# One set of key tiles, narrow maxima gathered four to a bank, and loops written out in a four-stage transformer kernel

## What was changed

- The scores and the maxima read the same key tile. There are two tiles, KB0 and KB1, that alternate by group; both have the rows of ones. The keys of the next group are loaded during the first block of a group, once and not twice.
- The 16 narrow banks of a block become 4: one bank takes the 65 keys for the four query tiles of one head, side by side (260 columns), and one reduction with a strided output takes all four maxima. There are still 64 narrow matmuls, now 16 for one bank, four in succession to the same 32 rows. A block has 116 banks, exactly 4 for each of the 29 steps.
- Each step has a fixed order: scores, two banks of maxima, scores, one bank, values, one bank. The turned output now stands ahead of the second scores of step 2.
- All hardware loops are written out, with waits on constants. The ring of three banks is the same, its order is computed for the whole run.
- Around the start: the rows of ones of KB0 are filled before the last stage is over; VectorE waits for all stores of the parts, and TensorE for the ones in Vg, ahead of the first maxima. Three waits on the copies of V and of the rests are added in stage c. The gathered rows GB lie in attn, and rest lies elsewhere.

```diff
-        KX = sb("KX", [P, G, KEYS], BF16, att)
+        KB1 = sb("KB1", [P, G, KEYS], BF16, att)
...
-        KM = sb("KM", [P, G, KEYS], BF16, att)
+        sb("to_CP", [P, 2048], F32, att)
+        KB0 = sb("KB0", [P, G, KEYS], BF16, att)
         QS = [sb(f"QS{i}", [P, G, QB], BF16, att) for i in range(NQ)]
+        KB = [KB0, KB1]
...
+        WIDE = KEYS // CH
+        SPANS = [(c, t, j) for c in [*range(T // CH, WIDE), *range(T // CH)] for t in range(4) for j in range(G // 2)]
+        for j in range(G // 2):
+            SPANS.insert(16 + 16 * j, (WIDE, None, j))
+        LAST = KEYS - WIDE * CH
+        OPS = len(SPANS)
+        assert OPS == 2 * KT
         LEAD = 4
 
-        def m_ops(kt):
-
-            at = range(M_OPS * (kt + LEAD) // KT, M_OPS * (kt + 1 + LEAD) // KT)
-            return [(1 + n // M_OPS, n % M_OPS) for n in at]
+        def m_op(i, kt, k):
+
+            n = 2 * (kt + LEAD) + k
+            return i + 1 + n // OPS, n % OPS
...
+        for i in range(-2, BLOCKS):
+            for kt in range(NEGATE if i == -2 else 0, KT):
+                for k in range(2):
+                    ahead, n = m_op(i, kt, k)
+                    if 0 <= ahead < BLOCKS:
+                        ring += [("m", ahead, n, 0), ("m", ahead, n, 1)]
+                    if k == 0 and kt == 2 and i >= 1:
+                        ring.append(("out", i - 1, 0, 0))
+                if kt == TURN and 0 <= i + 1 < BLOCKS:
+                    ring.append(("turn", i + 1, 0, 0))
+        ring.append(("out", BLOCKS - 1, 0, 0))
+        place = {slot: n for n, slot in enumerate(ring)}
...
-            group(0, False)
-            with sp.Fori(1, NG - 1) as g:
-                group(g, False)
-            group(NG - 1, True)
+            for i in range(BLOCKS):
+                g, qb = divmod(i, NQ)
+                sp.wait_ge(qk_mm, i * 2 * KT + 1)
+                if i + 2 < BLOCKS:
+                    load_q(i + 2)
+                if i == 0:
+                    sp.wait_ge(ones_ready, 2)
+                if qb == 0 and g + 1 < NG:
+                    for c in [*range(T // CH, NCH), *range(T // CH)]:
+                        load_k(g + 1, c)
+                if i + 1 < BLOCKS:
+                    load_m(i + 1)
...
+            pool.wait_ge(ck_out, 16 * 3)
+            pool.wait_ge(ph["b", "xs_ready"], 1)
+            pool.memset(KB[0][SR:SR + 32, :, :], 1.0).then_inc(ones_ready, 1)
+
+            pool.wait_ge(ones_ready, 1)
             pool.wait_ge(c_p2, NT)
             all_parts_out(pool)
-            pool.wait_ge(ck_out, 16 * 3)
-            pool.memset(KX[SR:SR + 32, :, :], 1.0).then_inc(fill_done, 1)
-            pool.wait_ge(fill_done, 1)
-            pool.memset(Vg[:, :, :, D:2 * D], 1.0).then_inc(fill_done, 1)
+            pool.memset(Vg[:, :, :, D:2 * D], 1.0).then_inc(vones_ready, 1)
...
+            all_parts_out(v)
+
+            def maxima(i, n, half):
+
+                c, t, j = SPANS[n]
+                v.wait_ge(mx_mm, 2 * (i * OPS + n) + half + 1)
+                bank = ring_bank(("m", i, n, half))
+                if t is None:
+                    v.reduce_max(mp[:, 2 * j + half::G, c], bank[:, 0:4 * LAST].rearrange("p (t k) -> p t k", t=4), AX).then_inc(mx_red, 1)
+                else:
+                    v.reduce_max(mp[:, t * G + 2 * j + half, c:c + 1], bank[:, :], AX).then_inc(mx_red, 1)
...
-            pe.sem_inc(pv_mm, PV0)
-
-            def maxima(g, qb, kt, part):
-
-                for k, (ahead, n) in list(enumerate(m_ops(kt)))[part]:
-                    if isinstance(g, int) and not 0 <= g * NQ + qb + ahead < NG * NQ:
-                        continue
-                    c, q = M_ORDER[n]
-                    t, h = divmod(q, G)
-                    gj, qj = g + (qb + ahead) // NQ, (qb + ahead) % NQ
-                    if n == 0:
-                        pe.wait_ge(q_in[qj], 16 * Q_LOADS * (gj + 1))
-                    if q == 0 and qj == 0:
-                        pe.wait_ge(km_in[c], 16 * K_LOADS * (gj + 1))
-                    wait_ring(pe, g, ("m", qb, kt, k))
-                    for n in range(4):
-                        at = t * P + n * QR
-                        ins = pe.matmul(ring_bank(("m", qb, kt, k))[n * QR:n * QR + QR, 0:width(c)], QS[qj][0:SR, h, at:at + QR],
-                                        KM[0:SR, h, c * CH:c * CH + width(c)], start=True, stop=True)
+            pe.wait_ge(c_v, NT)
+
+            def maxima(i, n, halves):
+
+                c, t, j = SPANS[n]
+                g, qb = divmod(i, NQ)
+                if n == 0 and 0 in halves:
+                    pe.wait_ge(q_in[qb], 16 * Q_LOADS * (g + 1))
+                if qb == 0 and 0 in halves:
+                    pe.wait_ge(km_in[c], 16 * K_LOADS * (g + 1))
+                for s in halves:
+                    slot = ("m", i, n, s)
+                    wait_ring(pe, slot)
+                    h = 2 * j + s
+                    bank = ring_bank(slot)
+                    for m in range(4):
+                        out_rows = slice(m * QR, m * QR + QR)
+                        if t is None:
+                            for tt in range(4):
+                                at = tt * P + m * QR
+                                ins = pe.matmul(bank[out_rows, tt * LAST:(tt + 1) * LAST], QS[qb][0:SR, h, at:at + QR],
+                                                KB[g % 2][0:SR, h, c * CH:KEYS], start=True, stop=True)
+                        else:
+                            at = t * P + m * QR
+                            ins = pe.matmul(bank[out_rows, :], QS[qb][0:SR, h, at:at + QR],
+                                            KB[g % 2][0:SR, h, c * CH:c * CH + CH], start=True, stop=True)
                     ins.then_inc(mx_mm, 1)
...
+            pe.wait_ge(vones_ready, 1)
+            for i in range(-2, BLOCKS):
+                if i >= 0:
                     pe.wait_ge(m_in, 16 * (i + 1))
-                    for kt in range(KT):
-                        scores(g, qb, kt, 0)
-                        maxima(g, qb, kt, slice(0, 1))
-                        scores(g, qb, kt, 1)
-                        maxima(g, qb, kt, slice(1, 3))
-                        if kt:
-                            if kt == 1 and behind:
-                                pe.wait_ge(oT_ready, i)
-                            weigh(g, qb, kt - 1)
-                        elif behind:
-                            weigh(g - (qb == 0), (qb - 1) % NQ, KT - 1)
-                        maxima(g, qb, kt, slice(3, None))
-                        if kt == 2 and behind:
-                            wait_ring(pe, g, ("out", qb, 2, 0))
-                            turn_out(i - 1, ring_bank(("out", qb, 2, 0)))
-                        if kt == TURN and follows:
-                            turn_maxima(g, qb)
-
-            group(0)
-            with pe.Fori(1, NG - 1) as g:
-                group(g)
-            group(NG - 1)
-            weigh(NG - 1, NQ - 1, KT - 1)
-            pe.wait_ge(mx_red, NG * NQ * M_OPS)
-            pe.wait_ge(mrow_ready, NG * NQ)
-            pe.wait_ge(norm_done, NG * NQ - 1)
-            turn_out(NG * NQ - 1, mx_ps[0])
-            pe.wait_ge(norm_done, NG * NQ)
-
-
-            run_slots(pe, linear_slot("e", w_pr))
+                for kt in range(NEGATE if i == -2 else 0, KT):
+                    if i >= 0:
+                        scores(i, kt, 0)
+                    ahead, n = m_op(i, kt, 0)
+                    if 0 <= ahead < BLOCKS:
+                        maxima(ahead, n, (0, 1))
+                    if kt == 2 and i >= 1:
+                        turn_out(i - 1)
+                    if i >= 0:
+                        scores(i, kt, 1)
+                    ahead, n = m_op(i, kt, 1)
+                    if 0 <= ahead < BLOCKS:
+                        maxima(ahead, n, (0,))
+                    if i >= 0 and kt:
+                        weigh(i, kt - 1)
+                    elif i >= 1:
+                        weigh(i - 1, KT - 1)
+                    if 0 <= ahead < BLOCKS:
+                        maxima(ahead, n, (1,))
+                    if kt == TURN and 0 <= i + 1 < BLOCKS:
+                        turn_maxima(i + 1)
+            weigh(BLOCKS - 1, KT - 1)
+            pe.wait_ge(mx_red, 2 * BLOCKS * OPS)
+            pe.wait_ge(mrow_ready, BLOCKS)
+            turn_out(BLOCKS - 1)
+            pe.wait_ge(norm_done, BLOCKS)
...
-            with pe.Fori(0, NQ - 1) as b:
-                token_block(b, False)
-            token_block(NQ - 1, True)
+            for b in range(NQ):
+                token_block(b, b == NQ - 1)
```

More of the change, by code:

```diff
@@ L40 @@
 SR = SLOTS * D
+MR = 3
+QR = P // 4
 E, RK, FF = 8, 64, 1024
@@ new lines, in build, with ring_bank, wait_ring @@
+        ring.append(("out", BLOCKS - 1, 0, 0))
+        place = {slot: n for n, slot in enumerate(ring)}
+        def ring_bank(slot):
+            return mx_ps[place[slot] % 3]
+        def wait_ring(pe, slot):
+            at = place[slot] - 3
```

(140 more changed lines are left out.)

229 lines of the change are left out of this document (78 added, 151 removed).

## The computation

```python
qkv = (x @ w_qkv.T).reshape(B, N, 3, H, D).transpose(2, 0, 3, 1, 4)
q, k, v = (qkv[0], qkv[1], qkv[2])
k = jnp.concatenate([extra_k, k], axis=2)
v = jnp.concatenate([extra_v, v], axis=2)
attn = jnp.einsum('bhnd,bhmd->bhnm', q * scale, k).astype(jnp.float32)
attn = jax.nn.softmax(attn, axis=-1).astype(dtype)
out = jnp.einsum('bhnm,bhmd->bhnd', attn, v)
out = out.transpose(0, 2, 1, 3).reshape(B, N, C)
return out @ w_proj.T + b_proj
```

## The kernel as it stood

| what | value |
|---|---|
| times of the kernel, us | 1904.67, 1876.26, 1905.38 (median 1904.67) |
| the profiled execution | 1876.35 us, span 1874.5 us |
| mean granted clock of TensorE | 0.96 |
| busy: PE, DVE, ACT | 1755.1, 1413.3, 1136.2 us |
| chain of waits, share by engine | PE 70%, DVE 21%, issue 4%, ACT 3% |
| first maximum on VectorE; first and last copy of turned maxima (16 of them, one a block) | 206.80; 283.9 and 1457.9 us |
| a block of 512 queries, (1457.9 - 283.9) / 15 | 78.3 us |
| window 1100 to 1150 us: PE, DVE, ACT busy, clock | 49.66, 47.71, 36.43 us, 1.00 |
| window 230 to 240 us (maxima of the first block): PE, DVE busy, clock | 8.91, 10.00 us, 0.50 |
| window 910 to 920 us: PE busy, clock | 6.39 us, 0.91 |
| window 920 to 930 us: PE busy, clock | 10.00 us, 0.75 |

### Its profile

The page is one execution under the profiler, slowest core; times in us unless marked ns, Lnnn a source line. Parts: engine busy times, 40 slices in busy tenths (PEclk is TensorE's granted clock), DMA queues, the critical chain, the costliest instruction groups (busy, mean ns, idle before and its releaser), DMA issues.

```text
span 1874.5 us, 52622 instructions
## 1 busy us (share of the span) xinstructions
PE 1755.1 (94%) x21489; PEld 753.9 (40%) x21489; DVE 1413.3 (75%) x2890; ACT 1136.2 (61%) x1341; POOL 42.9 (2%) x61
## 2 busy tenths in 40 slices
PE   3488899999999999999999999999999988999998
PEld 2357413444444444444344444444444243333343
DVE  5886898999999999999899999999999044022020
ACT  2323106777777777777677777777777954454533
POOL 0300300000000000000000000000000000000000
PEclk9799658999999999999999999999999998999999
DMA  6303610000212000021100021100000041000000
GB/s 194 112 1 74 171 30 10 11 2 11 60 38 46 2 11 2 23 59 44 31 2 11 4 51 38 43 22 6 7 2 2 2 130 73 1 11 11 0 12 12
DMA packets 58718, 64.26 MB, mean 34 GB/s; under 512 B 9722, under 2 KB 54524, under 8 KB 57980
## 3 DMA queue, kind: packets, MB, share of 16 engines
q1 hardware_dynamic: 55948, 57.78, 12.1%
q0 software_dynamic: 768, 2.10, 0.3%
q10 hardware_dynamic: 1776, 1.14, 0.3%
HBM read 48.15 MB, written 12.65 MB: 32 GB/s over the span
## 4 chain that ended last, share of the span: by engine, by line
PE 70%; DVE 21%; issue 4%; ACT 3%; DMA 1%; DVEq 0%; SPq 0%; ACTq 0%
PE pv_ps L1184 16%; PE mx_ps L1149 16%; PE sc_ps L1172 16%; DVE mp L912 15%; PE sc_ps L1032 11%; PE mx_ps L1032 5%; PE pv_ps L1032 3%; ACT PX L606 2%; DMA CK<-in_ctx 1%; DVE bn L760 1%; DVE xnew L773 1%; PE mx_ps L1191 1%; DVE tmp L764 0%; DVE X L768 0%; ACT sq_junk L508 0%
## 5 line engine op out<-in xcount | busy, mean ns | idle before, releaser
L912 DVE TENSOR_REDUCE mp<-mx_ps 128x1 f32<-128x512 f32 (+1 forms) x2048 | 1169.0, 627 | 61.0 <-PE mx_ps L1149 52.1
L606 ACT ACTIVATE PX<-sc_ps 128x1024 f32<-128x1024 f32 (+1 forms) x928 | 897.5, 1020 | 301.1 <-PE sc_ps L1172 301.0
L1149 PE MATMUL mx_ps<-KM,QS 96*32 96x512 bf16 (+1 forms) x8192 | 699.1, 374 | 20.0 <-DVE mp L912 12.8
L1172 PE MATMUL sc_ps<-QS,KX 99*32 99x512 bf16 x7360 | 560.6, 381 | 8.3 <-ACT PX L606 4.7
L1184 PE MATMUL pv_ps<-PX,Vg 128*32 128x512 f32 (+1 forms) x3712 | 483.9, 595 | 0.4 <-ACT PX L606 0.4
L1149 PEld LDWEIGHTS mx_ps<-KM,QS 96*32 96x32 bf16 x8192 | 223.3, 96 | 475.8 <-DVE mp L912 281.8
L1172 PEld LDWEIGHTS sc_ps<-QS,KX 99*32 99x32 bf16 x7360 | 193.1, 97 | 247.9 <-issue 76.5
L634 ACT ACTIVATE GE<-sc_ps 128x1024 f32<-128x1024 f32 x128 | 124.0, 1021 | 89.9 <-PE sc_ps L1032 89.9
L1184 PEld LDWEIGHTS pv_ps<-PX,Vg 128*32 128x32 f32 (+1 forms) x3712 | 110.0, 110 | 65.0 <-issue 1.6
L1032 PE MATMUL sc_ps<-UT,w1b 64*128 64x512 f32 x512 | 127.4, 616 | 3.6 <-ACT GE L634 3.6
L1015 DVE TENSOR_TENSOR Z<-pv_ps,CB 128x512 f32<-128x512 f32 x8 | 5.5, 692 | 122.0 <-PE pv_ps L1032 122.0
(11 more groups left out here) (153 smaller groups left out, 846.9 us busy)
## 6 DMA issues: line engine op xcount, KB each, us to landing
QS<-q_parts SPq DMA_DIRECT2D x96, 64.0 KB, 2.2
KM<-k_parts SPq DMA_DIRECT2D x28, 192.0 KB, 3.6
KX<-k_parts SPq DMA_DIRECT2D x28, 192.0 KB, 3.3
KM<-k_parts SPq DMA_DIRECT2D x28, 128.0 KB, 3.5
KX<-k_parts SPq DMA_DIRECT2D x28, 128.0 KB, 3.3
k_parts<-PB SPq DMA_DIRECT2D x12, 256.0 KB, 3.0
q_parts<-PB SPq DMA_DIRECT2D x12, 256.0 KB, 3.2
k_parts<-CP SPq DMA_DIRECT2D x3, 832.0 KB, 6.0
```

The costliest lines, as they stand in the source:

```text
L606: act.activation(PX[kt % PR][0:r, 2 * p:2 * p + 2, :], sc_ps[p][0:r, :, :], ACT.Exp, scale=D ** -0.5).then_inc(exp_done, 1)
L912: v.reduce_max(mp[:, q, c:c + 1], ring_bank(("m", qb, kt, k))[:, 0:width(c)], AX).then_inc(mx_red, 1)
L1149: ins = pe.matmul(ring_bank(("m", qb, kt, k))[n * QR:n * QR + QR, 0:width(c)], QS[qj][0:SR, h, at:at + QR], KM[0:SR, h, c * CH:c * CH + wi ...
L1172: ins = pe.matmul(sc_ps[p][n * QR:n * QR + w, h % 2, :], KX[0:SR + 3, h, at:at + w], QS[qb][0:SR + 3, h, :], start=True, stop=True)
```

## Expected

It took TensorE, streaming without a gap, and VectorE, about 95% busy, as nearly full in the attention. From 1876 us: -8 loop, -2 other loops, +7 start, -6 over 15 blocks, +5 remaining coupling: about 1873 us, range 1845 to 1903.

## Measured

The kernel now needs 1.4% more time.

The changed kernel took 1902.42 us, the median of four executions (1901.20 to 1903.35). Against the kernel before the ratio is 1.0139, with a 95% interval of 1.0119 to 1.0159: 1.4% slower, where 0.2% faster was forecast. The kernel before has two levels, 1875.3 to 1879.0 us at a mean clock of 0.96 and, in some executions, 1902.2 to 1905.9 us at 0.94; the ratio stands against the lower one, and all executions of the changed kernel have 0.942. Against the upper one, at the same clock, the changed kernel isn't slower. The profiled execution took 1902.26 us, its span is 1900.2 us, 25.7 us more than before.

A forecast was written before the change was run, and what follows sets the result against it.

The forecast's parts named there:

- The stall of 3.61 us at the turn of the loop and the half clock after it, 8 us: Attention, turn of the loop over groups: stall and following half clock go with the loop, about 8 us less in all.
- The start of the attention 8 us later: Before the first maxima: waits for the last store and the fill of Vg move the start from 206.80 to about 215 us.
- Fewer reductions give 1 us back ahead of the first block: Start of the attention: fewer reductions take 1 us off the 8 us later start, leaving +7 us in the sum.
- The coupling of TensorE and VectorE through three banks, up to 1.6 us a block, is relieved: Attention blocks: fewer narrow reductions and steps with five wide ones give TensorE at most 1.6 us a block back.
- Sixteen narrow products in a row cost 0.3 us more a bank, 1.2 us a block: Attention, narrow maxima: four successive products on one column group overlap little, adding 0.3 us a bank, 1.2 us a block.
- The other loops, 2 us: Loops other than the one over groups: 2 us less in the sum.

## Afterwards

### Why the prediction was wrong

**The main cause** of the 26 us (1902.4 us against 1876) is a fill on GpSimd that the change put beside stage b. It writes the ones of KB0 (32 partitions x 14596 bfloat16) in 12.40 us, from the moment at which the first normalised tile of stage b is ready. VectorE's normalisation of a later tile (xs), begun beside it, didn't end before the fill did: 12.43 us in place of 0.41. TensorE, idle 5.65 us between the stages already, stands another 8.59 us, and then works through all of stage b at a granted clock of 0.50. From first xs to last update the stage takes 85.6 us, where it took 48.1: 37.5 us. The fill alone, added to the kernel before, made that 1915.3 us in place of 1876, with the same two marks in its trace. With the fill moved late the changed kernel took 1864.1 us in one execution of four, at the mean clock of a full clock in stage b, and a mean of 1894.6 us in the other three; with only a quarter of the fill beside stage b two more executions took 1863.9 and 1865.3 us.

**What is the stall and what is the clock.** The step of stage b for one tile took 4.54 us at half clock and 2.5 us at full clock; over 14 tiles that is the greater part, about 28 us. These are two successive transposes each, with the fill moved late and then with useless matmuls ahead of the stage as well:

```profile
115.57 0.63 PE L995 MATMUL pv_ps<-cst,xs 128*128 128x128 f32 x2
120.11 0.63 PE L995 MATMUL mx_ps<-cst,xs 128*128 128x128 f32 x2
...
118.55 0.38 PE L995 MATMUL mx_ps<-cst,xs 128*128 128x128 f32 x2
121.06 0.38 PE L995 MATMUL mx_ps<-cst,xs 128*128 128x128 f32 x2
```

The length of the stage parts the same way: 48.1 us at full clock, 76.7 at half clock without the stall, 85.6 with both, so 28.6 us for the clock and 8.9 for the stall. Whole executions say the same: with the fill moved late, 1864.1 us at the one clock and a mean of 1894.6 us at the other, 30.5 us apart. At equal, half clock the fill costs 7.8 us. That the clock follows what TensorE does ahead of and in the stage, and not the fill by itself, was shown by filling the time in which it stood: with useless matmuls in both gaps, fill and 12.43 us stall in place, the clock was 1.00 through stage b in six of six executions and the time fell from 1902.4 to 1888.0 us, although the useless work itself holds the stage back by another 14 us. The clock had fallen before the fill began, in the 5.65 us between the stages; with the stall of 8.59 us behind them it didn't come back before the stage was over.

**The clock was near the edge before.** The kernel before itself has executions of 1902.2 to 1905.9 us at a mean clock of 0.942 to 0.944, six of some twenty. No trace of one of these was taken; the same mean clock and the same distance of 28 us make it likely that their stage b runs at half clock, which was seen in a trace of the changed kernel with its fill moved late (1893.4 us, 0.944). Against these executions the changed kernel, 1902.4 us, lost nothing, as the 12 us that the rest of the change saves outweigh the 8 us of the stall. What it lost is the chance of the full clock. With the whole fill beside stage b and nothing to keep TensorE busy, all of eight executions, four of each of two kernels, had the low clock. With a quarter of it or none there, in three variants of the changed kernel, seven of twelve had it; with useless matmuls in the gap ahead of the stage, none of twelve. For the changed kernel alone four of four against seven of twelve could be chance; the same fill in the kernel before, four of four against six of some twenty, hardly. Whether the rest of the change makes the low clock more frequent these counts don't tell. What decides between the two levels when there is only the shorter gap stays open.

**The step of the prediction that failed is one that it didn't take.** Its sum had terms for the loops, the start of the attention and the blocks, and no term for the fill, though the change lists it: it took stage b at the 48.1 us of the kernel before without a reason, where it took 85.6. It looked for where a removed wait ended and not for what the moved instruction runs beside. The range, 1845 to 1903 us, held the time only because it was wide, and by less than 1 us. Without stage b, the differences of the two traces sum to 25.7 - 37.5 = -11.8 us, which is what the execution of 1864.1 us shows too: the forecast gain of 3 us was too small for the rest of the kernel, for the reasons below. (Its terms add up to 1872 us and not 1873.)

**The terms that it had:**

- *The stall of 3.61 us at the turn of the loop and the half clock after it, 8 us:* right, and 1 us too large. The block with the turn took 84.6 us where the others took 77.7, so 6.9 us; the changed kernel has no such block.
- *The start of the attention 8 us later:* right. TensorE stands 12.31 us between stage c and the maxima, where it stood 4.3.
- *Fewer reductions give 1 us back ahead of the first block:* 3.1 us, from 77.1 to 74.0.
- *The coupling of TensorE and VectorE through three banks, up to 1.6 us a block, is relieved:* right, but an ordinary block takes 77.7 us before and after. A step with four banks is 2.60 us, 12 passes of 0.217 us. But the new place of the turned output, ahead of two banks of maxima, makes TensorE stand 0.99 us in each block until VectorE has written attn: 14.1 us in all. With the output put last in its step that wait was gone and 14 us with it (1850.0 against 1864.1 us, both with the fill moved late). A block then takes 76.5 us, so the lighter maxima are worth some 1.2 us a block, and the wait took them back; the prediction had no term for this wait either. Of the 11.5 us over the 15 blocks 6.9 are the loop's, 3.9 those of the first block (80.0 to 76.1 us), which starts at half clock in both kernels (what shortened it isn't shown), and about 1 us is left for all others.
- *Sixteen narrow products in a row cost 0.3 us more a bank, 1.2 us a block:* mis-sized. Two banks of them delay the next scores by 0.25 to 0.33 us, 0.5 to 0.7 us a block, where the products of 16 single banks at some 0.035 us each took about 0.56: at most 0.1 us more. They overlap better than was thought: each is shown 194 ns long, and 32 pass in that time.
- *The other loops, 2 us:* from the last turned maxima to the end 4.3 us less, more than forecast; the runs don't part the loops from the rest there.

**What the pages state.** The Trainium skill, "SBUF — State Buffer", section "Who interferes with whom", has VectorE and GpSimd share a pair of ports; when VectorE works in a mode that uses both of its ports, whoever issues first holds the pair for the whole instruction. It has tensor_scalar among the operations that can enter such a mode, and tensor_reduce never. This case's traces agree on all three: xs, a tensor_scalar, stood 12.43 us for a fill of 12.40 us and 3.32 us for one of 3.28 us, and with the fill moved late 22 reductions ran beside it in 13.24 us, 0.60 us from one to the next, as 50 of them in 29.98 us did after it. The Trainium skill, "TensorE: Matmul & The Clock Gate", section "What's actually happening", says that "the default state is throttled, and activity releases the throttle". The useless work that kept the clock at 1.00 agrees; but from 120 to 160 us the changed kernel's TensorE is shown busy for 40.00 of 40 us, and its clock stayed at 0.50. There the measurement decides.

### What to carry to other kernels

When an instruction on a lightly used engine moves, look up what the other engines do in its new place: a fill of some 12.3 us beside reductions didn't slow them, and one beside a tensor_scalar on the critical path cost 8 to 9 us and the clock of a stage, 29 more. Where a stage starts after an idle gap of TensorE, read its granted clock, and compare times only at equal clock; a few useless matmuls in the gap are a cheap test of what the clock is worth. When an order through a ring of banks changes, look at who frees each bank: a slow reader in the middle of a step (0.99 us a block here) can eat what a lighter load gave. And take the gain of a block from ordinary blocks and not from a mean that holds a turn of a loop.

### What was not expected of the hardware

- After 5.65 and 8.59 us of idleness TensorE stayed at 1.2 GHz to the end of stage b, from 120 to 180 us in rows that show it busy for 60 of 60 us; with the fill moved late it did so after the 5.65 us alone. In the trace of the kernel before the same stage, after the same 5.65 us, was back at 2.4 GHz by 110 us.
- One VectorE instruction of 0.41 us took 12.43 us, the length of a fill on GpSimd that wrote other memory; the profile counts it as busy (9.60 of 10 us from 100 to 110), so nothing but its duration gives it away.
- 32 matmuls of 65 columns into 32 rows each, four in succession on the same rows, took 0.25 to 0.33 us, 8 to 10 ns each.
